# The end of a graph layer: order of the last products, of the last sums and of the last loads

## The diff under test

The last visit's steps 14 and 15 are multiplied product by product: both steps of P1, then both of P2, and so on (`sweep=RING`); the visit leaves the loop for that. Two products instead of four are copied out of PSUM, and the sums with the C of the first pass are eleven operations on single blocks, each waiting for the bank that it reads; the projection waits for the sixth and the eleventh. The loads of the last rows of x and of the last C are issued by GpSimd behind its edge loads instead of by SyncE behind the stores. The square root and the reciprocal of the standard deviation work on two tiles at once, and the last tile is normalised by VectorE instead of GpSimd.

```diff
--- before.py
+++ after.py
...
@@ -72,6 +72,8 @@
 
     COMBINES, COPIES = 7, 4
     COPIED = [P1, P5, P3, P4]
+
+    LAST_HALVES = 6, 11
     B12_RING = 4
 
 
...
@@ -220,8 +224,19 @@
                 pool.dma_start(c_sb[:, half:half + 2, :], c_first[c, :, half:half + 2, :],
                                accum_op=ALU.add).then_inc(merged[half // 2], 16)
 
+            def load_last():
+                half = TILES // 2
+                pool.wait_ge(t_ready, SPLITS * len(GROUPS))
+                pool.dma_start(x_last_first, x_last_tiles[:, half:]).then_inc(x_last_loaded, 16)
+                pool.wait_ge(deg_widened, LAST)
+                pool.dma_start(x_last_second, x_last_tiles[:, :half]).then_inc(x_last_loaded, 16)
+                used = (VISITS - 1) * STEPS + STEPS - SLOTS + FREED
+                pool.wait_ge(converted, 2 * used)
+                pool.wait_ge(counted, used)
+                pool.dma_start(c_last, c_first[LAST]).then_inc(c_last_loaded, 16)
+
             def normalise_last(m):
-                pool.wait_ge(last_rstd_ready, m + 1)
+                pool.wait_ge(last_rstd_ready, m // 2 + 1)
                 nc.gpsimd.tensor_scalar(rows_last[:, m], rows_last[:, m], last_mean[:, m:m + 1],
                                         last_rstd[:, m:m + 1], ALU.add, ALU.mult).then_inc(last_normalised, 1)
 
@@ -244,7 +259,8 @@
                         merge(c - 1, C11, 4)
                     if t == SLOTS:
                         merge(c - 1, C21, COMBINES)
-            for m in range(TILES):
+            load_last()
+            for m in range(TILES - 1):
                 normalise_last(m)
 
         @block.sync
@@ -299,16 +315,11 @@
             with sp.Fori(0, LAST - 1) as c:
                 finish_tiles(c)
             finish_tiles(LAST - 1, True)
-            half = TILES // 2
-            sp.dma_start(x_last_first, x_last_tiles[:, half:]).then_inc(x_last_loaded, 16)
-            sp.wait_ge(deg_widened, LAST)
-            sp.dma_start(x_last_second, x_last_tiles[:, :half]).then_inc(x_last_loaded, 16)
-            used = (VISITS - 1) * STEPS + STEPS - SLOTS + FREED
-            sp.wait_ge(converted, 2 * used)
-            sp.wait_ge(counted, used)
-            sp.dma_start(c_last, c_first[LAST]).then_inc(c_last_loaded, 16)
             for m in range(TILES):
-                sp.wait_ge(last_normalised, m + 1)
+                if m < TILES - 1:
+                    sp.wait_ge(last_normalised, m + 1)
+                else:
+                    sp.wait_ge(last_tile_normalised, 1)
                 sp.dma_start(out_tiles[LAST * TILES + tile_of(m)], rows_last[:, m]).then_inc(last_stored, 16)
             for k in range(OUTS):
                 sp.wait_ge(stored[k], 16 * LAST * TILES // OUTS)
@@ -362,11 +373,14 @@
                             done.then_inc(multiplied, PLAIN_INC[k])
 
 
-            def visit(v, plain, after_plain=False, c_done=None, first=False):
-
-                for t in range(STEPS):
+            def visit(v, plain, after_plain=False, c_done=None, first=False, sweep=0):
+
+
+                steps = [(t, b) for t in range(STEPS - sweep) for b in range(PRODUCTS)]
+                steps += [(t, b) for b in range(PRODUCTS) for t in range(STEPS - sweep, STEPS)]
+                for t, b in steps:
                     ring = t % RING
-                    for b, (s, f) in enumerate(FACTORS):
+                    for s, f in FACTORS[b:b + 1]:
                         if b == P1:
                             pe.wait_ge(converted, v * (2 * STEPS) + (2 * t + 1))
                         if b == P6:
@@ -391,7 +405,7 @@
                                                     stop=(t == STEPS - 1 and part == 1),
                                                     skip_group_check=True)
                         done.then_inc(multiplied, 1)
-                    if c_done is not None:
+                    if c_done is not None and b == PRODUCTS - 1:
                         if t == 3:
                             if first:
                                 pe.wait_ge(combined, v * COMBINES)
@@ -417,18 +431,19 @@
             pe.wait_ge(u_loaded, 16)
             pe.wait_ge(consts_ready, 2)
             visit(FIRST + 1, 2, after_plain=True, c_done=0, first=True)
-            with pe.Fori(2, CHUNKS) as c:
+            with pe.Fori(2, LAST) as c:
                 visit(c + FIRST, 2, c_done=c - 1)
+            visit(VISITS - 1, 2, c_done=LAST - 1, sweep=RING)
             pe.wait_ge(rectified, LAST * TILES)
             sum_degrees(LAST)
-            pe.wait_ge(copied, VISITS * COPIES)
+            pe.wait_ge(copied, VISITS * COPIES - 2)
             for m in range(TILES):
+
+
                 if m == 0:
-                    pe.wait_ge(last_combined, 1)
+                    pe.wait_ge(last_sums, LAST_HALVES[0])
                 if m == TILES // 2:
-                    pe.wait_ge(last_combined, 2)
-                if m == P6 or m == P7:
-                    pe.wait_ge(combined, (VISITS - 1) * COMBINES + {P6: 2, P7: 5}[m])
+                    pe.wait_ge(last_sums, LAST_HALVES[1])
                 if m == BANK7:
                     pe.wait_ge(rdeg_ready, CHUNKS)
                 project(m, m)
@@ -486,9 +501,9 @@
                                      ACT.Copy).then_inc(converted, 1)
 
 
-            def copy_product(v, which):
+            def copy_product(v, which, done=None):
                 bank = COPIED[which]
-                act.wait_ge(multiplied, products(v, STEPS - 1, bank + 1))
+                act.wait_ge(multiplied, products(v, STEPS - 1, bank + 1) if done is None else done)
                 target = c_sb[:, C12, :] if which == 0 else p_copies[:, which - 1, :]
                 nc.scalar.activation(target, acc[bank][:, :], ACT.Copy).then_inc(copied, 1)
 
@@ -524,13 +539,16 @@
                 act.wait_ge(projected, LAST * TILES + m + 1)
                 nc.scalar.activation(rows_last[:, m], acc[m][:, 0:D], ACT.Relu).then_inc(rectified, 1)
 
-            def find_std_last(m):
-                tile, one = LAST * TILES + m, slice(m % 2, m % 2 + 1)
-                act.wait_ge(mean_step, MEAN_STEPS * tile + MEAN_STEPS)
+            def sum_squares_last(m):
+                act.wait_ge(mean_step, MEAN_STEPS * (LAST * TILES + m) + MEAN_STEPS)
                 nc.scalar.activation(x_last(m), rows_last[:, m], ACT.Square, bias=last_mean[:, m:m + 1],
-                                     accum_out=sum_sq[:, one]).then_inc(squares_summed, 1)
-                act.wait_ge(squares_summed, tile + 1)
-                nc.scalar.activation(last_std[:, m:m + 1], sum_sq[:, one], ACT.Sqrt, bias=eps[:, :],
+                                     accum_out=last_sq[:, m:m + 1]).then_inc(squares_summed, 1)
+
+
+            def find_std_last(k):
+                two = slice(2 * k, 2 * k + 2)
+                act.wait_ge(squares_summed, LAST * TILES + 2 * k + 2)
+                nc.scalar.activation(last_std[:, two], last_sq[:, two], ACT.Sqrt, bias=eps[:, :],
                                      scale=1.0 / D).then_inc(std_ready, 1)
 
             def plain_visit(v, c_free=None, before=True):
@@ -604,15 +622,16 @@
             with act.Fori(2, CHUNKS) as c:
                 visit(c + FIRST, c_done=c - 1, c_free=(projected, c * TILES - TILES))
             act.wait_ge(projected, LAST * TILES)
-            for which in range(COPIES - 1):
-                copy_product(VISITS - 1, which)
+            for which in range(2):
+                copy_product(VISITS - 1, which, products(VISITS - 1, STEPS - RING, RING * (COPIED[which] + 1)))
             widen_degrees(LAST)
-            copy_product(VISITS - 1, COPIES - 1)
             for m in range(TILES + 1):
                 if m < TILES:
                     rectify_last(m)
                 if m:
-                    find_std_last(m - 1)
+                    sum_squares_last(m - 1)
+                if m and m % 2 == 0:
+                    find_std_last(m // 2 - 1)
 
         @block.vector
         def _(dve):
@@ -710,11 +729,41 @@
                 dve.wait_ge(multiplied, products(v, STEPS - 1, 2))
                 nc.vector.tensor_copy(c_sb[:, C12], acc[BANK[C12]][:, :]).then_inc(combined, COMBINES)
 
-            def add_last(half, count):
+
+
+            def combine_last():
+                done = products(VISITS - 1, STEPS - RING, 0)
+                copies = (VISITS - 1) * COPIES
+                dve.wait_ge(copied, copies + 1)
+                dve.wait_ge(multiplied, done + RING * (P2 + 1))
+                nc.vector.tensor_tensor(c_sb[:, C11], acc[P2][:, :], c_sb[:, C12], ALU.add).then_inc(last_sums, 1)
+                dve.wait_ge(multiplied, done + RING * (P6 + 1))
+                nc.vector.tensor_tensor(c_sb[:, C22], acc[P6][:, :], c_sb[:, C12], ALU.add).then_inc(last_sums, 1)
                 dve.wait_ge(c_last_loaded, 16)
-                dve.wait_ge(combined, (VISITS - 1) * COMBINES + count)
```

(52 more changed lines are left out.)

## The computation

```python
def reference(x, adj, U):            # x: 8192 x 256 fp32, adj: 8192 x 8192 int32 of 0 and 1, U: 256 x 256
    a = adj.astype(float32)
    deg = sum(a, axis=0)
    agg = einsum('ji,jd->id', a, x) / deg[:, None]
    y = x + relu(einsum('id,kd->ik', agg, U))
    return (y - mean(y)) / sqrt(var(y) + 1e-5)      # mean and var over each row of 256
```

## Where the time went without the edit

| | us |
|---|---|
| time, median of 3 runs (lowest, highest) | 940.02 (939.79, 943.73) |
| the profiled execution's own time | 942.86 |
| its span | 941.2 |
| TensorE busy with matmuls, whole span | 908.7 (97%) |
| VectorE busy | 757.9 (81%) |
| ScalarE busy | 652.7 (69%) |
| GpSimd busy | 201.6 (21%) |
| granted TensorE clock, 905 to 918 us | 1.00 |
| granted TensorE clock, 924 to 930 us | 0.53 |
| TensorE busy between 918 and 924 us | 0.63 |
| first row of the last chunk scaled (VectorE, L749) | 926.50 |
| sums of the last degrees on TensorE end | 918.94 |

### Profiler output for the unedited kernel

How to read it: one execution, slowest core, us unless ns; L and a number is a source line. 1 busy time by engine, 2 the same in 40 slices (tenths; PEclk the granted TensorE clock), 3 DMA queues, 4 the chain that set the end, 5 groups by cost and what they waited for, 6 DMA issues and landing times.

```text
span 941.2 us, 14406 instructions
## 1 busy us (share of the span) xinstructions
PE 908.7 (97%) x3988; PEld 738.6 (78%) x3988; DVE 757.9 (81%) x1134; ACT 652.7 (69%) x890; POOL 201.6 (21%) x284
## 2 busy tenths in 40 slices
PE   6999999999999999999999999999999999999994
PEld 5778878888887878787778888878878788787883
DVE  6576788887879797898766788897888988889875
ACT  5786666667566666676777676777867778677774
POOL 3112212131222212121112112122131221312102
PEclk9999999999999999999999999999999999999997
DMA  9999979899897979799989999989989899898922
GB/s 151 147 129 115 98 95 106 87 115 88 114 99 102 103 99 105 123 115 130 159 108 123 121 131 102 141 110 126 148 96 138 110 124 154 93 135 113 129 71 108
DMA packets 100283, 109.67 MB, mean 117 GB/s; under 512 B 6944, under 2 KB 97312, under 8 KB 99104
## 3 DMA queue, kind: packets, MB, share of 16 engines
q0 software_dynamic: 71648, 74.47, 83.3%
q1 hardware_dynamic: 28336, 34.61, 11.6%
q10 hardware_dynamic: 272, 0.26, 0.1%
HBM read 293.86 MB, written 16.78 MB: 330 GB/s over the span
## 4 chain that ended last, share of the span: by engine, by line
PE 77%; DVE 7%; ACT 6%; issue 5%; DMA 3%; SPq 0%; DVEq 0%; ACTq 0%; POOLq 0%; POOL 0%
PE acc L389 62%; PE acc L357 9%; PE acc L334 3%; PE acc L336 3%; DVE s_ring L671 3%; DMA x_raw<-x 2%; ACT p_copies L493 2%; ACT s_ring L485 1%; ACT t_parts L457 1%; DVE p_copies L691 1%; DVE edges L665 1%; DVE c_sb L701 1%; DVE c_sb L696 1%; ACT c_sb L493 1%; DMA edges<-c_first 1%
## 5 line engine op out<-in xcount | busy, mean ns | idle before, releaser
L389 PE MATMUL acc<-s_ring,t_parts 128*128 128x512 f32 x3136 | 742.8, 394 | 4.6 <-DVE s_ring L671 2.5
L389 PEld LDWEIGHTS acc<-s_ring,t_parts 128*128 128x128 f32 x3136 | 586.4, 188 | 137.1 <-DVE s_ring L671 7.6
L671 DVE TENSOR_TENSOR s_ring<-edges 128x1536 fp32r<-128x1536 uint8 x224 | 393.5, 1757 | 109.8 <-PE acc L389 95.4
L478 ACT ACTIVATE s_ring<-edges 128x1024 fp32r<-128x1024 uint8 x224 | 237.1, 1059 | 171.1 <-PE acc L389 120.1
L213 POOL DMA_DIRECT2D edges<-adj x256 | 184.3, 727 | 645.4 <-DVE deg_bytes L680 359.5
L470 ACT ACTIVATE s_ring<-edges 128x1024 fp32r<-128x1024 uint8 x256 | 267.9, 1047 | 5.9 <-PE acc L389 3.6
L357 PE MATMUL acc<-s_ring,t_parts 128*128 128x512 f32 x384 | 102.8, 397 | 11.0 <-ACT s_ring L485 9.1
L680 DVE TENSOR_TENSOR deg_bytes<-deg_bytes,edges 128x512 uint16 (+1 forms) x256 | 107.4, 420 | 1.2
L357 PEld LDWEIGHTS acc<-s_ring,t_parts 128*128 128x128 f32 x384 | 71.8, 190 | 31.3 <-ACT s_ring L485 14.6
L665 DVE TENSOR_TENSOR edges<-edges 128x1024 uint16<-128x1024 uint16 x128 | 87.8, 686 | 3.5 <-DMA edges<-adj 2.6
L517 ACT ACTIVATE x_raw<-rows,neg_mean 128x256 f32<-128x256 f32 x56 | 28.6, 510 | 53.4 <-DVE neg_mean L734 53.4
(11 more groups left out here) (54 smaller groups left out, 317.6 us busy)
## 6 DMA issues: line engine op xcount, KB each, us to landing
edges<-adj POOLq DMA_DIRECT2D x256, 256.0 KB, 8.7
x_raw<-x SPq DMA_DIRECT2D x32, 256.0 KB, 7.3
c_first<-c_sb SPq DMA_DIRECT2D x8, 1024.0 KB, 3.9
x_raw<-x SPq DMA_DIRECT2D x56, 128.0 KB, 6.6
c_sb<-c_first POOLq DMA_DIRECT2D x14, 512.0 KB, 7.0
out<-rows SPq DMA_DIRECT2D x56, 128.0 KB, 5.7
edges<-c_first SPq DMA_DIRECT2D x1, 1024.0 KB, 7.2
out<-edges SPq DMA_DIRECT2D x8, 128.0 KB, 1.7
```

Source lines behind the costliest of these rows:

```text
L389: done = nc.tensor.matmul(acc[b][:, :], t_parts[:, t, part * PRODUCTS + f, :], s_ring[:, ring, s, :], start=(t == 0 and part == 0), stop=( ...
L478: nc.scalar.activation(s_ring[:, ring, S1:A22 + 1, :], edges[:, slot, 2:5:2, :], ACT.Copy).then_inc(converted, 1)
L671: nc.vector.tensor_tensor(s_ring[:, ring, S3:S4 + 1, :], edges[:, slot, 1:4, :], edges[:, slot, 0:3, :], ALU.subtract).then_inc(subtracted, 1)
```

## Expected

TensorE, busy 97% of the span, bounds everything before about 905 us. First row 4.7 us earlier, square roots 0.2 to 0.7 and projections about 0.8 sum to about 5.8 us: 940.0 to 934.2 us, range 932.4 to 936.4.

## Timing with the edit

Run time went down by 0.64%.

The changed kernel takes 936.85 us (median of 10 runs, 934.04 to 937.76), the kernel before, timed beside it, 942.12 us (median of 10, 939.79 to 943.84). The ratio is 0.9936, 95% interval 0.9925 to 0.9948: 6.0 us less, between 4.9 and 7.1. The forecast was 934.2 us against 940.0, a ratio of 0.9938, with a range of 932.4 to 936.4 us, which is 0.9919 to 0.9962 of 940.0. As a ratio the result lies in the range. As a time it lies 0.45 us above it, but the kernel before took 2.1 us more here than in the runs that the forecast started from.

The account below looks back on a forecast made before the run.

Parts of the forecast that it names:

- The late fetch opens the hole at the end: Before the first projection: last C, issued at 915.14 us behind SyncE's stores, delays it to 923.71; on GpSimd about 20 us earlier.
- First row scaled 4.7 us earlier: At the end of the degree sums: first row scaled at about 921.8 instead of 926.50 us, behind all eleven sums on VectorE.
- idle time on TensorE for the sweep: In the last steps: first product waits for step 15's conversion, costing 0.7 to 1.2 us of new TensorE idle time.
- the sixth sum: Sums with the last C on VectorE: the sixth of eleven, about 0.69 us each, estimated at 918.3 us.
- the eleventh 10.4: Sums with the last C on VectorE: the last one estimated at 921.5 us, before the fifth tile needs it.
- Slow projections cost about 0.8 us: Tile loop after the first scaled row: its start suffered from slow projections before; full clock gives about 0.8 us more.
- Four square roots fewer give 0.2 to 0.7 us: Tile loop of ScalarE and VectorE: four fewer roots at 0.30 us each, start partly hidden, give 0.2 to 0.7 us.
- two stores back to back: Last tile: normalising it on VectorE instead of GpSimd saves little, since two stores are issued one behind the other.
- After the last normalisation 4.1 us remain as they are: End of the program, after the last normalisation at 937.10 us: the remaining 4.1 us were to stay unchanged.

## Review

### Why the prediction was right, and where its sum was wrong

The main cause of the gain of 6 us: the fetch of the last C no longer holds up the sums of the last chunk, because the 1 MB of x that stood right ahead of it on SyncE, and C itself, are fetched about 20 us and more earlier by GpSimd. With the three loads moved alone the kernel before gains 4.4 us (ratio 0.9953, interval 0.9936 to 0.9969); with them put back into the changed kernel nothing of the gain is left (943.84 us against 942.93 for the kernel before, ratio 1.0008). With only the two loads of x moved, C still on SyncE behind the stores, the kernel before gains 4.4 us as well (0.9953, interval 0.9938 to 0.9968).

In the traces either set of moved loads shortens the end by 5.45 us: the first row is scaled 2.9 us earlier, since VectorE no longer waits 2.8 us for C, the projections run at full clock and the tile loop behind that row takes 1.3 us less, and GpSimd's shorter closing drain saves another 1.3 us. The last part is no work of the fetch of C; it went with the loads of x.

Times "behind the last conversion" below count from the start of ScalarE's last conversion of a first half of a step, which every kernel has (911.37 us in the kernel before, 912.59 us in the changed kernel).

- *The late fetch opens the hole at the end.* Right. C is issued about 20 us earlier, and the 4.77 us of idle time ahead of the first projection are gone. The reason given, that C stands behind the stores of the chunk before, was not enough for the kernel before. Between the last store and C stand two loads of x, 512 KB each, and taking them away is enough: without them C is issued 2.7 instead of 3.8 us behind the last conversion and lands in 5.2 instead of 7.2 us, at 919.5 us, 0.2 us before the sums of that kernel want it. Whether C moved alone, with the loads of x left on SyncE, would have gained as much was not run. For the eleven sums of the changed kernel the place behind the stores would not do, by an estimate from those rows: they want C 4.3 us behind the last conversion (916.91 - 912.59), and behind the stores it lands 7.9 us behind it (919.5 - 911.62). From there to the first scaled row it took 6.3 us in the changed kernel with its loads back on SyncE (930.01 - 923.72), so that row would come near 14.2 us instead of 10.6. That combination was not run either. The Trainium skill, page DMA: Bandwidth & Descriptors, section Issuing engines are not separate DMA queues, says that transfers started by ScalarE, SyncE or GpSimd run on the same 16 DMA engines and interleave. By that section, GpSimd helps by when it issues and not by being another path; the traces agree, as the fetch of C takes 5.9 to 7.1 us in the four kernels in which GpSimd issues it, and 5.2 us on SyncE once the loads of x are gone from beside it.
- *First row scaled 4.7 us earlier.* It was 4.53 (15.13 to 10.60 us behind the last conversion). The steps of that estimate held but for small differences: 0.61 us of idle time on TensorE for the sweep (a little under the forecast 0.7 to 1.2), the sixth sum ends 7.2 us behind the last conversion (forecast 918.3 - 911.37 = 6.9), the eleventh 10.4 (forecast 10.1), and the projections run without a stop at full clock. Of the 4.53 us, the loads bring 2.87 and the sweep 1.28, since in the changed kernel without it the row comes at 11.88 us. The remaining 0.38 us is the difference between that kernel and the kernel before with its loads moved (12.26), and goes to the splitting of the sums and the fewer copies.
- *Slow projections cost about 0.8 us.* The cause was right and the size too small: 1.3 us. With matmuls added to the kernel before only to keep TensorE busy, the stretch from the first scaled row to the last normalisation fell from 11.15 to 9.87 us, at a first row no earlier.
- *Four square roots fewer give 0.2 to 0.7 us.* Right in the loop, but not at the end: against the changed kernel with single square roots and the last tile on GpSimd, the loop takes 0.62 us less (9.25 against 9.87) and the end comes 0.20 us earlier. The last two tiles now finish within 0.4 us and their stores follow each other. That two stores back to back would eat the gain of the last tile was said; that they eat most of the pairing too was not.
- *After the last normalisation 4.1 us remain as they are.* This is the step that failed. They became 3.4 (935.1 - 931.74). The term left out is GpSimd's closing drain, 3.9 us before and 2.1 us after, which held the end of the program 1.3 us beyond SyncE. Where it is short, as in the changed kernel, SyncE closes last. In the kernel before with the loads moved alone, the end came 2.24 us behind the last normalisation instead of 3.55.

So the end itself gained 7.3 us in the two records, 1.5 more than the 5.8 of the sum, nearly all of it from the drain (0.9 net of the stores) and the clock (0.5). The timed gain of 6.0 us, between 4.9 and 7.1, lies close to the 5.8 and doesn't quite reach the 7.3. One profiled execution of each kernel is kept, and its times at the end don't say what the other executions did: in each of the five timed kernels whose ratio is below 1 the end gained 0.4 to 1.3 us more in the traces than by the timed ratio, so the end of the kept execution of the kernel before may have been longer than its usual one, which is not shown. The forecast came out well as a total, in part by luck: two of its terms were too small, and the timed gain fell short of what the traces add up to.

### What to carry to other kernels

A load that is wanted at the end belongs ahead of loads that are wanted later, and on an engine that has nothing left to wait for: 1 MB of x, needed 4 us after C, stood in front of it and made it land 3 us later, which put off the first scaled row by 2.9 us. When a load is late, look first at what lies directly ahead of it and beside it in its queue, and test that alone, before blaming the wait that it stands behind. And read the closing instructions of every queue: an engine that is idle can still end last.

### What the runs showed of the hardware that was not expected

- GpSimd's drain at the end of the program took 3.9, 3.9 and 4.0 us in the three kernels with the loads of x on SyncE, and 1.85 to 2.1 us in the five with them on GpSimd. Where it was long, the program ended 0.8 to 1.3 us after SyncE could have closed it. C on SyncE or on GpSimd makes little difference (1.85 and 1.93 us). Why it is so stays open.
- The length of an idle stretch did not by itself decide TensorE's clock. After 1.53 us of idle time (changed kernel without the sweep) the first projections ran at 1.2 GHz, a pair in 1.06 to 1.19 us; after 1.91 us (kernel before with the loads moved) they ran at 2.4 GHz, a pair in 0.59 to 0.67 us. The Trainium skill, page TensorE: Matmul & The Clock Gate, section What's actually happening, says that the clock follows recent activity and is judged at moments that run freely of the kernel, so that they fall differently from run to run; the two traces are in line with that but don't show it, as each is a single execution.
- The last conversion starts anywhere from 909.6 to 912.6 us in eight records, while from the first subtraction of edges to it there are 836.6 to 836.9 us in each: nearly all of the scatter of this kernel's records arises in its first 76 us. The granted clock from 10 to 20 us was between 0.53 and 0.83 there, but the runs don't show it to be the cause.
- A normalisation of one tile on GpSimd takes 0.55 us alone and 0.83 us when it starts together with VectorE's scaling of a row, which reads two tiles from SBUF. Where GpSimd started 0.09 us ahead (kernel before, 930.70 us), its normalisation took 0.55 us and VectorE's scaling 0.73 us instead of 0.48. The Trainium skill, page SBUF — State Buffer, section SBUF: two separate sides, describes a pair of ports that GpSimd and VectorE share and lock against each other, for an operation of VectorE with two SBUF inputs among others; these durations agree with it.
